# Expert rows written back in token order by indirect stores from the expert stage, and read with plain transfers in the last stage

## The chip, the cores and the metric

The kernel runs on one core of a Trainium2 chip. The metric is the device time of one execution in microseconds (us). Before the change three runs took 1036.33, 1036.86 and 1038.11 us, median 1036.86.

## The reference

128 images of 3x224x224 are cut into 64 patches each, projected to 128 features, joined by a class token and multiplied by a position table. A windowed attention (64 steps back, softmax, a 256x128 output head with a sigmoid) is added, then a mixture of experts with a shared expert and a feed-forward behind it:

```python
h = _L0_tok_ref(x, W, b, class_token, pos_embed)          # 128 x 65 x 128
h = h + _L0_attn_ref(_layernorm(h), W_c)
h = h + _L0_ffn_ref(_layernorm(h), ...)

# in _L0_ffn_ref, E = 16 experts, top 2, D = 128, DH = 512:
h = layer_norm(x, ln_in_g, ln_in_b)
gate = softmax((h @ router_w + router_b) / 0.7)
vals, idx = top_k(gate, 2)
comb = sum(one_hot(idx, E) * vals[..., None], axis=-2)
eh = silu(einsum('bsd,edh->ebsh', h, ew1) + eb1)
ey = einsum('ebsh,ehd->ebsd', eh, ew2) + eb2
mix = einsum('bse,ebsd->bsd', comb, ey)
shared = (silu(h @ sw1 + sb1) @ sw2 + sb2) * 0.25
moe_out = mix + shared
ff_out = silu(layer_norm(moe_out, ...) @ ff_w1 + ff_b1) @ ff_w2 + ff_b2
return x + moe_out + ff_out
```

The last result is 128 x 65 x 128. The two chosen experts of a token are computed only for that token, so its rows have to travel to the expert and back.

## The kernel before

The 8320 tokens lie in 65 tiles of 128; groups of four tiles make 16 groups, and the class tokens are one tile more. Three stages follow one another.

**Stage 1** (to about 500 us) makes patches, attention and routing. TensorE multiplies the patches (`patch`, L1311); for each group VectorE (`body` in `block.vector`, L955) normalises the token rows into `z` (L1025), finds the two experts of each token and a position for each of the two in `posf`, keeps the positions in `pos_all` (L1073) and in `posg` (L1074). GpSimd scatters every row twice into `z_rows` in DRAM by `posg`, one indirect DMA for each tile and choice (`scatter`, L778 to 787). `z_rows` has a fixed space of CAP rows for each expert.

**Tables** (about 505 to 520 us). VectorE works out which expert has tile j of 256 rows (`ejc`) and where its rows begin (`rowj`). It also works out how far each position moves when the results are packed: a comparison over 2080 columns (L1118), a product on GpSimd (L807), and a sum and an addition inside the expert stage (L1166, L1167).

**Stage 2, the experts** (523 to 813 us) runs over j = 0 to 79, tiles of 256 rows. Three orders written out by hand set its work:

- SP (SyncE) issues the loads. For each j from 4 on, `expert_rows` (L449) reads the row number from a table, waits, and loads 256 rows into `zin[j % 4]` (L452); then `expert_weights` (L438) reads the expert's number, loads `w1b[j % 4]` (L441) and `w2b[j % 4]` (L443), 256 KB each. The wait ahead of the rows is for `tin_done`: the transposes of tile j-4 have left the buffer. SP issues in order: a wait ahead of the rows stands ahead of the weights too.
- TensorE (`step2`, L1450) transposes the rows of j+1 (`t_in`, L1424), multiplies tile j with the first weights (`up`, L1435, 12 matmuls) and tile j-1 with the second (`down`, L1446, 16 matmuls in the trace).
- VectorE (`step2`, L1149) splits the transposed rows of j+1 in a high and a low part (`split_rows`, L1145 and L1147), then the first weights of j+2 (`split_w1`, L1138 and L1140), which waits for their load and for the `up` of tile j, then adds the bias to the result of j-1 (`rows_out`, L1131) and signals `yout_ready`. GpSimd then stores `yout` with one plain DMA (`store_y`, L815) into the next 256 rows of `y_rows`. The rows of a DRAM tensor stand in the order of the tiles j, not of the tokens.

```python
def expert_rows(j, n, row=None):
    row = first_row(j) if row is None else row
    sp.wait_ge(tin_done, j - 3) if n >= 4 else None
    sp.dma_start(zin[n % 4], z_rows[...]).then_inc(zin_loaded[n % 4], 16)
```

**Stage 3** (from 813 us) takes the groups q = 0 to 16 (the last has one tile). GpSimd gathers the two expert rows of each token from `y_rows` by `gidx`, one indirect DMA for each tile and choice, 8 to a group (`gather`, L827 to 838), and between them takes the power for the norm (`rstd`, L768 to 770). VectorE copies the indices (`copy_idx`, L1180), adds the rows of the first choice (`mix0`, L1193) and the second (`mix1`, L1204; both L1189), takes statistics (`mix_stats`), normalises (`z_out`, L944) and splits (`h4_low`, L1228). TensorE multiplies the shared expert (`sh_up`, `sh_down`) and the feed-forward (`ff_up`, L1473; `ff_down`, L1508). SP loads `ht3` (L495) and stores the output (L506).

Of the kernel before, what the change touches and what calls it, by code (L numbers as in the profile page):

```python
# [22 lines left out]
U32 = mybir.dt.uint32  # L23
# [46 lines left out]
C_END = C_TILE + 1  # L70
# [11 lines left out]
def constants():  # L82
# [12 lines left out]
    c[:, C_TILE] = np.arange(P)  # L95
    return c


def build(nc, consts, x, tok_w, tok_b, cls_tok, pos, w_c, ln_g, ln_b, r_w, r_b, ew1, eb1, ew2, eb2,
          sw1, sb1, sw2, sb2, f_g, f_b, fw1, fb1, fw2, fb2, out):  # L100
    with ExitStack() as ctx:
# [10 lines left out]
        z_rows = dram("z_rows", [ZROWS, D])  # L112
        y_rows = dram("y_rows", [EXPERT_TILES * EROWS, D])
# [25 lines left out]
        pos_all = sb("pos_all", [P, TILES * TOPK])  # L139
# [22 lines left out]
        zin = [carve(EH * D).rearrange("p (h d) -> p h d", h=EH) for _ in range(4)]  # L162
# [40 lines left out]
        fm = sb("fm", [P, max(4 * GTOK, TILES * TOPK * E)])  # L203
# [4 lines left out]
        past = fm[:, 0:TILES * TOPK * E].rearrange("p (s e) -> p s e", e=E)  # L208
        shift = xs[:, :, :].rearrange("p i s -> p (i s)")[:, 0:TILES * TOPK]
# [3 lines left out]
        z = [tm(f"z{u}") for u in range(2)]  # L213
# [29 lines left out]
        gidx = [sb(f"gidx{u}", [P, GT * TOPK], U32) for u in range(2)]  # L243
# [5 lines left out]
        dsh = sb("dsh", [P, E])  # L249
# [8 lines left out]
        zeros = sb("zeros", [P, EH * D])  # L258
# [5 lines left out]
        def tiles_of(b, w=D):  # L264
# [36 lines left out]
        tail_ready, past_ready, shift_ready, ejt_ready, tej_done = (  # L301
            sem("tail_ready"), sem("past_ready"), sem("shift_ready"), sem("ejt_ready"), sem("tej_done"))
# [10 lines left out]
        idx_ready, sb2q_ready = sem("idx_ready"), sem("sb2q_ready")  # L313
        gathered = [[sem(f"gathered{s}{u}") for u in range(2)] for s in range(TOPK)]
# [55 lines left out]
        def zero_tails(eng, first):  # L370

            eng.wait_ge(tail_ready, 1)
            with eng.Fori(0, E // 8) as e:
                rows = [eng.value_load(tail[0:1, bass.ds(e * 4 + (first + n), 1)], min_val=0, max_val=ZROWS - EROWS)
                        for n in range(4)]
                for row in rows:
                    eng.dma_start(z_rows[bass.ds(row, EROWS)].rearrange("(h p) d -> p h d", p=P), zsrc)\
                       .then_inc(tails_zeroed, 16)
# [5 lines left out]
        def _(sp):  # L384
# [33 lines left out]
            for s in range(2, SPARE_TILES):  # L418
                at = E * CAP + s * EROWS
                sp.dma_start(z_rows[at:at + EROWS].rearrange("(h p) d -> p h d", p=P), zsrc).then_inc(spare_zeroed, 16)  # L420
# [95 lines left out]
            one(step3, GROUPS - 6)  # L516
            store_out(GROUPS - 5)
            load_ht(GROUPS, 0, (GROUPS - 5) * 6 + 12, 1)
            for q in range(GROUPS - 4, GROUPS):
                store_out(q)  # L520
# [239 lines left out]
        def _(pool):  # L760
# [12 lines left out]
            for u in range(2):  # L773
                at = E * CAP + u * EROWS
                pool.dma_start(z_rows[at:at + EROWS].rearrange("(h p) d -> p h d", p=P), zsrc).then_inc(z_free[u], 16)
# [17 lines left out]
            def step(g, k, h):  # L793
# [29 lines left out]
            for k in range(2):  # L823
                pool.wait_ge(y_free[k], 16 * (EXPERT_TILES // 2))


            def gather(q, k, s, nt=GT, lo=0):  # L827

                if lo == 0:
                    if s == 0:  # L830
                        pool.wait_ge(idx_ready, q + 1)
                    if not (isinstance(q, int) and q < 2):
                        pool.wait_ge((mix0_done, mix_done)[s], q - 1)
                    plain(pool)
                for t in range(lo, nt):
                    n = t * TOPK + s
                    pool.indirect_dma_start(gat[k][:, t, s], None, y_rows,  # L837
                                            bass.IndirectOffsetOnAxis(gidx[k][:, n:n + 1], 0)).then_inc(gathered[s][k], 16)

            def norms3(q):  # L840
                rstd(var4_ready, q + 1, rstd1[:, :], var1[:, :], rstd4_ready)

            def step3(q, k, h, b=GT, a=GT):
                if b:
                    gather(q + 2, k, 1, min(b, GT // 2))
                norms3(q + 1)
                if b == GT:
                    gather(q + 2, k, 1, b, GT // 2)
                if a:
                    gather(q + 3, 1 - k, 0, a)  # L850

            gather(0, 0, 0)
            gather(0, 0, 1)
            gather(1, 1, 0)
            norms3(0)
            gather(1, 1, 1)
            gather(2, 0, 0)
            step3(0, 0, 0)
# [718 lines left out]
```

## Time and profile before

| | before |
|---|---|
| median of 3 runs | 1036.86 us |
| the profiled execution's own time | 1037.06 us |
| its span, first to last instruction | 1035.4 us |
| TensorE busy, weight loads | 906.4 us (88%), 744.5 us (72%) |
| VectorE, ScalarE, GpSimd busy | 668.7, 581.1, 452.4 us |
| granted TensorE clock, mean | 0.953 |
| HBM read, written | 150.15 MB, 35.85 MB |

The span is what the profile divides among engines; the time measured from outside is 1.66 us more. An engine's share of the span is a mean over stages that have different limits, so each stage is read by itself. A wait is named after what ended it.

### The profile page before, as it was taken

The page shows a single profiled execution, that of the slowest core. Times are in us where ns is not written, and L with a number is a line of the kernel's source. Part 1 is how long each engine was busy: PE and PEld are TensorE (multiplying, and loading weights), DVE is VectorE, ACT ScalarE, POOL GpSimd, SP SyncE. Part 2 cuts the span into 40 slices and gives each one's busy share as a digit, 9 for nine tenths or more (in the row PEclk, how much of TensorE's full clock was granted, in tenths as well). Part 3 has the DMA queues.
Part 4 walks back from the last instruction along what each step waited for, and adds up shares of the span by engine and source line. Part 5 has one row for each costly group of instructions (what it writes and reads, how often), then busy time and mean ns, then how long its engine had stood idle before and what let it go on. Part 6 is the DMA issues. An engine that isn't in the chain of part 4 may idle for free.

```text
span 1035.4 us, 21771 instructions
## 1 busy us (share of the span) xinstructions
PE 906.4 (88%) x5346; PEld 744.5 (72%) x5346; DVE 668.7 (65%) x2129; ACT 581.1 (56%) x1024; POOL 452.4 (44%) x408
## 2 busy tenths in 40 slices
PE   1899999999999999985158999999999758999986
PEld 1677777777777777763158999999999535555554
DVE  8367788777777777764436666666666255666563
ACT  2556666666666666642135565656555445665654
POOL 6012545454544455543721222212121477777760
PEclk9799999999999999995569999999999989999999
DMA  9977777777777777411386888888888223323321
GB/s 231 243 222 219 213 216 216 217 216 216 218 218 218 220 218 218 129 41 41 116 273 199 245 252 244 249 249 249 245 249 229 77 56 86 87 82 89 91 74 34
DMA packets 208007, 186.39 MB, mean 180 GB/s; under 512 B 16909, under 2 KB 182378, under 8 KB 207722
## 3 DMA queue, kind: packets, MB, share of 16 engines
q1 hardware_dynamic: 192400, 156.82, 53.4%
q0 software_dynamic: 12256, 27.81, 8.2%
q10 hardware_dynamic: 3322, 1.44, 0.6%
q8 instruction: 10, 0.16, 0.1%
q14 instruction: 19, 0.16, 0.0%
HBM read 150.15 MB, written 35.85 MB: 180 GB/s over the span
## 4 chain that ended last, share of the span: by engine, by line
PE 56%; POOL 14%; issue 13%; DVE 10%; DMA 3%; ACT 2%; SPq 1%; DVEq 0%; POOLq 0%; ACTq 0%
PE bank L1311 19%; PE bank L1446 14%; PE bank L1435 11%; POOL region L837 9%; POOL rstd L770 3%; PE bank L1316 3%; PE bank L1424 2%; PE bank L1346 1%; DMA region<-y_rows,gidx 1%; PE bank L1324 1%; DVE region L872 1%; POOL region L364 1%; PE bank L1332 1%; DVE i L1041 1%; PE bank L1388 1%
## 5 line engine op out<-in xcount | busy, mean ns | idle before, releaser
L1311 PE MATMUL bank<-xf,wp 128*128 128x256 f32 x1280 | 313.7, 391 | 1.4 <-ACT xf L569 1.4
L1311 PEld LDWEIGHTS bank<-xf,wp 128*128 128x128 f32 x1280 | 234.3, 190 | 43.4 <-ACT xf L569 1.7
L677 ACT ACTIVATE region<-bank,cols 128x256 f32<-128x256 f32 x320 | 135.3, 478 | 119.4 <-PE bank L1435 119.3
L770 POOL TENSOR_TENSOR rstd<-var,neghalf 128x4 f32<-128x4 f32 (+2 forms) x51 | 92.8, 1820 | 248.4 <-DVE var L953 161.9
L569 ACT ACTIVATE xf<-region 128x1024 f32<-128x1024 f32 x160 | 174.0, 1134 | 3.2 <-PE bank L1311 3.2
L786 POOL DMA_INDIRECT z_rows<-z,posg x130 | 150.6, 1158 | 37.6 <-issue 37.6
L815 POOL DMA_DIRECT2D y_rows<-region x80 | 58.4, 730 | 234.3 <-DVE region L1131 225.3
L1446 PE MATMUL bank<-region 128*128 128x128 f32 x1280 | 156.6, 276 | 0.0
L1446 PEld LDWEIGHTS bank<-region 128*128 128x128 f32 x1280 | 150.9, 193 | 0.0
L837 POOL DMA_INDIRECT region<-y_rows,gidx x130 | 129.7, 997 | 39.8 <-issue 36.9
L1435 PE MATMUL bank<-parts 128*128 128x256 f32 x960 | 136.6, 292 | 3.7 <-DVE parts L1147 2.8
L1435 PEld LDWEIGHTS bank<-parts 128*128 128x128 f32 x960 | 121.8, 193 | 5.0 <-issue 4.3
L872 DVE COPY region<-region 32x1792 f32<-32x1792 f32 x96 | 104.8, 1092 | 13.1 <-DMA region<-in_x 10.2
L1473 PE MATMUL bank<-parts,wparts 128*128 128x512 f32 (+1 forms) x306 | 84.1, 421 | 17.5 <-DVE parts L1228 14.7
L1473 PEld LDWEIGHTS bank<-parts,wparts 128*128 128x128 f32 x306 | 56.8, 195 | 37.8 <-DVE parts L1228 17.5
L698 ACT ACTIVATE region<-bank,cols 128x512 f32<-128x512 f32 (+1 forms) x102 | 66.7, 669 | 25.4 <-PE bank L1473 25.2
L1508 PE MATMUL bank<-region 128*128 128x512 f32 (+1 forms) x136 | 63.7, 574 | 0.0
L1145 DVE CAST parts<-region 128x256 fp32r<-128x256 f32 x80 | 23.8, 297 | 60.5 <-ACT region L667 41.6
L1140 DVE TENSOR_TENSOR parts<-region,parts 128x512 fp32r<-128x512 f32 x80 | 55.4, 692 | 2.7
L1131 DVE TENSOR_TENSOR region<-bank,xf 128x256 f32<-128x256 f32 x80 | 33.9, 424 | 33.4 <-issue 27.1
L1316 PEld LDWEIGHTS bank<-cst,region 128*128 128x128 f32 x195 | 22.9, 142 | 37.9 <-issue 15.9
L667 ACT ACTIVATE region<-bank,cols 128x256 f32<-128x256 f32 x80 | 45.3, 566 | 6.9 <-PE bank L1424 6.9
(173 smaller groups left out, 1175.5 us busy)
## 6 DMA issues: line engine op xcount, KB each, us to landing
region<-in_x SPq DMA_DIRECT2D x384, 196.0 KB
region<-in_L_ffn_ew SPq DMA_DIRECT2D x160, 256.0 KB, 3.5
region<-z_rows SPq DMA_DIRECT2D x80, 128.0 KB, 3.0
y_rows<-region POOLq DMA_DIRECT2D x80, 128.0 KB, 3.2
out<-region SPq DMA_DIRECT2D x65, 64.0 KB
ht_dram<-hT SPq DMA_DIRECT2D x16, 256.0 KB, 3.5
r_dram<-rr SPq DMA_DIRECT2D x16, 256.0 KB, 3.7
region<-ht_dram SPq DMA_DIRECT2D x16, 256.0 KB, 5.4
```

The source lines that it names most:

```text
L569: ins = act.activation(xquad[i].rearrange("p q t j -> p t q j"), src[:, :, 4 * i:4 * i + 4].rearrange("p t (q j) -> p t q j", j=2), ACT.Copy)
L677: act.activation(ehT[n % 2][:, c], bank[1 + c][:, 0:EROWS], ACT.Silu, bias=bias[c])\
L698: act.activation(dst[:, 0:w], bank[b][:, 0:w], ACT.Silu, bias=bias).then_inc(u_used, 1)
L770: pool.tensor_tensor(dst, var, neghalf[:, 0:var.shape[1]], ALU.pow).then_inc(ready, 1)
L786: pool.indirect_dma_start(z_rows, bass.IndirectOffsetOnAxis(posg[k][:, n:n + 1], 0), z[k][:, t], None).then_inc(z_free[k], 16)
L837: pool.indirect_dma_start(gat[k][:, t, s], None, y_rows, bass.IndirectOffsetOnAxis(gidx[k][:, n:n + 1], 0)).then_inc(gathered[s][k], 16)
L872: dve.tensor_copy(dst, src).then_inc(block_moved, 1)
L1311: ins = pe.matmul(out_cols, wp[:, s], cols_in, start=s == 0, stop=s == MAIN - 1)
L1435: ins = pe.matmul(bank[1 + c][:, 0:EROWS], w[n % 2][:, c * P:(c + 1) * P], v[n % 2], start=i == 0, stop=i == len(terms) - 1)
L1446: ins = pe.matmul(bank[5 + n % 2][:, i * P:(i + 1) * P], ehT[n % 2][:, c, i * P:(i + 1) * P], w2b[n % 4][:, c], start=c == 0, stop=c == EC ...
L1473: ins = pe.matmul(dst, w[:, c * P:(c + 1) * P], v[:, 0:nt * P], start=i == 0, stop=i == len(terms) - 1)
L1508: ins = pe.matmul(bank[4][:, 0:nt * P], fw2_t[:, c], ffs[:, c, 0:nt * P], start=c == 0, stop=c == EC - 1)
```

## The change

The result rows of stage 2 go back to token order as they are made, and stage 3 has no indirect transfer left.

- A row of `z_rows` has two numbers more (130 instead of 128 columns): twice its token's number, and its token's first expert. They are written in `body` by two small copies a group; the copy into `pos_all` goes. Pad rows carry numbers that name no token.
- `z_rows` is read as `(p h) d`: each partition gets two neighbouring rows.
- In `rows_out` VectorE compares the row's first expert with the tile's own (`ejb`, broadcast by one matmul ahead of the stage), adds the outcome to twice the token number, and takes the minimum with a spare row's number: two small instructions, the second waiting for the first. `zin` is therefore read until `rows_out` of its tile, and `expert_rows` waits for `yout_ready` instead of `tin_done`.
- `store_y` is two indirect DMAs of 128 rows each into `y_tok`, by `dsti`.
- The packing of the positions goes (L1101, L1102, L1118, L807, L1166, L1167), and so do `copy_idx` and `gather`. SP loads both rows of a whole group with one plain DMA of 512 KB (`load_gat`).

```diff
-        y_rows = dram("y_rows", [EXPERT_TILES * EROWS, D])
+        y_tok = dram("y_tok", [TOPK * TOKENS + 2 * EROWS, D])
...
             def expert_rows(j, n, row=None):
                 row = first_row(j) if row is None else row
-                sp.wait_ge(tin_done, j - 3) if n >= 4 else None
-                sp.dma_start(zin[n % 4], z_rows[bass.ds(row, EROWS)].rearrange("(h p) d -> p h d", p=P))\
+                sp.wait_ge(yout_ready, j - 3) if n >= 4 else None
+                sp.dma_start(zin[n % 4], z_rows[bass.ds(row, EROWS)].rearrange("(p h) d -> p h d", p=P))\
                   .then_inc(zin_loaded[n % 4], 16)
...
+            def load_gat(q, k, nt=GT):
+
+                if not (isinstance(q, int) and q < 2):
+                    sp.wait_ge(mix_done, q - 1)
+                src = y_tok[0:TOPK * TOKENS].rearrange("(p t k) d -> p t (k d)", p=P, k=TOPK)
+                sp.dma_start(gat[k][:, 0:nt].rearrange("p t k d -> p t (k d)"), src[:, bass.ds(q * GT, nt)])\
+                  .then_inc(gat_loaded[k], 16)
+
             def step3(q, k, h):
+                load_gat(q + 4, k)
                 store_out(q)
                 load_ht(q + 5, (k + 5) % 2, q * 6 + 12)
-            for q in range(2, 5):
+            load_ht(2, 0, SC)
+            for k in range(2):
+                sp.wait_ge(y_free[k], 16 * EH * (EXPERT_TILES // 2))
+            for q in range(2):
+                load_gat(q, q)
+            for q in range(3, 5):
                 load_ht(q, q % 2, SC * (q - 1))
+            for q in range(2, 4):
+                load_gat(q, q % 2)
...
-            pool.wait_ge(past_ready, 1)
-            pool.tensor_tensor(past, past, bc(dsh[:, :].unsqueeze(1), [P, TILES * TOPK, E]), ALU.mult)\
-                .then_inc(shift_ready, 1)
...
             def store_y(j, n):
+
                 pool.wait_ge(yout_ready, j + 1)
                 plain(pool)
-                pool.dma_start(y_rows[bass.ds(j * EROWS, EROWS)].rearrange("(h p) d -> p h d", p=P), yout[n % 2])\
-                    .then_inc(y_free[n % 2], 16)
+                for i in range(EH):
+                    pool.indirect_dma_start(y_tok, bass.IndirectOffsetOnAxis(dsti[n % 2][:, i:i + 1], 0),
+                                            yout[n % 2][:, i], None).then_inc(y_free[n % 2], 16)
...
-            def gather(q, k, s, nt=GT, lo=0):
...
+            for q in range(2):
+                norms3(q)
+            with pool.Fori(2, GROUPS + 1) as q:
+                norms3(q)
...
                 normalise(z[k], h2, mv2, rstd2[:, GT:2 * GT], nt).then_inc(z_ready, 1)
+                dve.tensor_copy(z[k][:, 0:nt, D:D + 1], cst[:, bass.ds(tile + C_TOK, nt)].unsqueeze(2))
...
+                dve.tensor_copy(z[k][:, 0:nt, D + 1:ZW], i8[:, 0:nt, 0:1])
...
-                dve.tensor_copy(pos_all[:, bass.ds(slot, nk)], posf[:, 0:nk])
...
                 if n > 1:
-                    dve.wait_ge(y_free[n % 2], h_ * 16)
+                    dve.wait_ge(y_free[n % 2], h_ * (16 * EH))
+
+                dve.scalar_tensor_tensor(out=dstf[n % 2][:, :].unsqueeze(2), in0=zin[n % 4][:, :, D + 1:ZW],
+                                         scalar=ejb[:, bass.ds(j, 1)], in1=zin[n % 4][:, :, D:D + 1],
+                                         op0=ALU.is_equal, op1=ALU.add).then_inc(dstf_ready, 1)
+                dve.wait_ge(dstf_ready, j + 1)
+                dve.tensor_tensor(dsti[n % 2][:, :], dstf[n % 2][:, :],
+                                  cst[:, C_CAP + n % 2 * EH:C_CAP + (n % 2 + 1) * EH], ALU.min)
                 dve.wait_ge(down_done, j + 1)
                 dve.tensor_tensor(yout[n % 2], bank[5 + n % 2][:, 0:EROWS].rearrange("p (h d) -> p h d", h=EH),
                                   bc(bias.unsqueeze(1), [P, EH, D]), ALU.add).then_inc(yout_ready, 1)
...
-            dve.wait_ge(shift_ready, 1)
-            tlink(dve.tensor_reduce(shift[:, :], past, AX.X, ALU.add))
-            tlink(dve.tensor_tensor(pos_all[:, :], pos_all[:, :], shift[:, :], ALU.add))
...
+            pe.matmul(bank[7][:, 0:EXPERT_TILES], ones[:, :], ejd[:, :], start=True, stop=True).then_inc(ejb_done, 1)
```

SP in the loop of stage 2, one tile, before. A row is the line, the instruction, what it writes and reads, and what it waits for; `region<-z_rows` is `zin`, `region<-in_L_ffn_ew` are the weights.

```order
L447 TENSOR_LOAD rowj
L447 ISA x2
L451 REGISTER_ALU
L452 ISA [waits tin_done]
L452 DMA region<-z_rows 128x2x128
L439 REGISTER_ALU
L439 TENSOR_LOAD ejc
L439 ISA x2
L441 ISA [waits w1l_ready]
L441 DMA region<-in_L_ffn_ew 128x512
L443 DMA region<-in_L_ffn_ew 128x4x128 [waits down_done]
```

The same after the change:

```order
L453 TENSOR_LOAD rowj
L453 ISA x2
L457 REGISTER_ALU
L458 ISA [waits yout_ready]
L458 DMA region<-z_rows 128x260
L445 REGISTER_ALU
L445 TENSOR_LOAD ejc
L445 ISA x2
L447 ISA [waits w1l_ready]
L447 DMA region<-in_L_ffn_ew 128x512
L449 DMA region<-in_L_ffn_ew 128x4x128 [waits down_done]
```

The order is the same; the first of the three waits is now for `yout_ready`, and both weight loads still stand behind it.

VectorE in the same loop after the change, from the split of the weights of one tile (`parts`) to the result of the tile three before it (`region<-bank,xf`). Before, the same stretch had neither the row on `dstf` nor that on `dsti`.

```order
L1133 CAST parts<-region 128x512 [waits w1_loaded2]
L1134 REGISTER_ALU
L1135 TENSOR_TENSOR parts<-region,parts 128x512 [waits w1h_ready]
L1114 ISA
L1114 TENSOR_LOAD ejc
L1114 ISA x2
L1117 ISA
L1119 REGISTER_ALU [waits y_free1]
L1119 SCALAR_TENSOR_TENSOR dstf<-region,ejb 128x2
L1123 TENSOR_TENSOR dsti<-dstf,cst 128x2 [waits dstf_ready]
L1126 ISA [waits down_done]
L1126 TENSOR_TENSOR region<-bank,xf 128x256
```

The two new instructions stand between the split and the result whose signal SP now waits for.

## Rows read from the trace of the kernel before

**Rows 1.** The page's busy tenths in 40 slices of 25.9 us.

```profile
PE   1899999999999999985158999999999758999986
...
POOL 6012545454544455543721222212121477777760
```

**Rows 2.** By stage: stretch, length, busy us of each engine, clock, DMA.

```profile
core 0: us, PE busy (x) PEld busy (x) DVE busy (x) ACT busy (x) POOL busy (x), PEclk, DMA share, GB/s
25.00:440.00 415.00, 395.39 (x2030) 317.56 (x2031) 305.40 (x1074) 266.16 (x368) 182.25 (x128) 0.99 0.75 214
...
560.00:780.00 220.00, 220.00 (x1918) 219.80 (x1917) 142.22 (x321) 131.18 (x336) 46.65 (x64) 1.00 0.83 246
...
844.35:985.00 140.65, 128.84 (x489) 78.91 (x487) 83.96 (x299) 85.15 (x127) 110.63 (x109) 0.99 0.31 86
```

**Rows 3.** Timeline of stage 2: start us, us, engine, line; idle before and its releaser.

```profile
651.36 0.39 SPq L452 DMA_DIRECT2D region<-z_rows  x1
...
652.58 0.36 SPq L441 DMA_DIRECT2D region<-in_L_ffn_ew  x1
...
653.72 0.42 DVE L1131 TENSOR_TENSOR region<-bank,xf 128x256 f32<-128x256 f32 x1 [0.68 <-issue]
...
655.61 0.43 DVE L1138 CAST parts<-region 128x512 fp32r<-128x512 f32 x1 [0.20 <-DMA region<-in_L_ffn_ew]
...
656.97 0.43 DVE L1131 TENSOR_TENSOR region<-bank,xf 128x256 f32<-128x256 f32 x1 [0.21 <-issue]
```

**Rows 4.** Timeline: VectorE signals a result, and SP's issue that waits for it.

```profile
855.72 0.68 DVE L1240 TENSOR_TENSOR region<-bank,region 128x512 f32 x1
...
856.72 4.08 SPq L506 DMA_DIRECT2D out<-region  x4
```

**Rows 5.** Issue to landing: weights L441 in 560:780 us, the first alone, scatters L786.

```profile
DMA to landing us min/median/max: 2.7/3.3/4.1
...
DMA to landing us min/median/max: 3.0/3.0/3.0
...
DMA to landing us min/median/max: 3.0/3.7/4.7
```

**Rows 6.** Group of L1131 by line, 560 to 780 us.

```profile
L1131 DVE TENSOR_TENSOR region<-bank,xf 128x256 f32<-128x256 f32 x64 | 27.2, 424 | 23.6 <-issue 23.6
```

**Rows 7.** Timeline of the tables: two small VectorE instructions, the second waiting for the first.

```profile
507.15 0.17 DVE L1106 TENSOR_REDUCE ejt<-cmp 128x1 f32<-128x16 f32 x1
507.36 0.17 DVE L1107 TENSOR_TENSOR cmp<-cmp,nt 128x16 f32<-128x16 f32 x1
```

**Rows 8.** Timeline: `rows_out` of tiles 0, 76 and 79.

```profile
538.67 0.42 DVE L1131 TENSOR_TENSOR region<-bank,xf 128x256 f32<-128x256 f32 x1 [0.35 <-issue]
...
805.20 0.42 DVE L1131 TENSOR_TENSOR region<-bank,xf 128x256 f32<-128x256 f32 x1
...
812.80 0.42 DVE L1131 TENSOR_TENSOR region<-bank,xf 128x256 f32<-128x256 f32 x1 [1.36 <-PE bank L1446]
```

**Rows 9.** GpSimd's gathers by line, 840 to 1000 us.

```profile
L837 POOL DMA_INDIRECT region<-y_rows,gidx x110 | 109.9, 999 | 32.0 <-issue 31.7 <-DVE gidx L1181 0.3
```

**Rows 10.** Timeline of stage 3: last store, `mix1` of 0, `ff_up` of 0, 1, 14.

```profile
813.99 0.72 POOL L815 DMA_DIRECT2D y_rows<-region  x1 [1.06 <-DVE region L1131]
...
829.22 1.14 DVE L1189 SCALAR_TENSOR_TENSOR region<-region,w_all 128x128 f32<-128x128 f32 x4 [2.29 <-DMA region<-y_rows,gidx]
...
838.23 4.71 PE L1473 MATMUL bank<-parts,wparts 128*128 128x512 f32 x12 [2.26 <-DVE parts L1228]
...
853.69 3.02 PE L1473 MATMUL bank<-parts,wparts 128*128 128x512 f32 x12 [0.51 <-DVE parts L1228]
...
1009.52 3.03 PE L1473 MATMUL bank<-parts,wparts 128*128 128x512 f32 x12 [0.87 <-DVE parts L1228]
```

**Rows 11.** Chain: `up` early in stage 2 and late (start us, us).

```profile
530.54 2.90 PE bank L1435 x12
...
804.36 1.44 PE bank L1435 x12
```

More of the change, by code:

```diff
@@ L69 @@
 C_ID, C_MASK, C_CLS, C_KEEP, C_IOTA, C_PREF, C_BASE, C_TILE = 0, 128, 192, 193, 194, 210, 338, 354
-C_END = C_TILE + 1
+C_TOK, C_NONE = C_TILE + 1, C_TILE + 1 + TILES
+C_CAP = C_NONE + 2
+C_END = C_CAP + 2 * EH
+ZW = D + 2
 V_EB1, V_EB2 = 0, E * EC
@@ L95, in constants @@
     c[:, C_TILE] = np.arange(P)
+    c[:, C_TOK:C_TOK + TILES] = TOPK * (np.arange(P)[:, None] * TILES + np.arange(TILES)[None])
+    c[:, C_NONE] = 2 * TOPK * TOKENS
+    c[:, C_NONE + 1] = -1
+    c[:, C_CAP:C_CAP + 2 * EH] = TOPK * TOKENS + np.arange(P)[:, None] * 2 * EH + np.arange(2 * EH)[None]
     return c
@@ L161, in build @@
         w2b = [carve(W).rearrange("p (c d) -> p c d", c=EC) for _ in range(4)]
-        zin = [carve(EH * D).rearrange("p (h d) -> p h d", h=EH) for _ in range(4)]
+        zin = [carve(EH * ZW).rearrange("p (h d) -> p h d", h=EH) for _ in range(4)]
         h2T = [carve(EROWS) for _ in range(2)]
@@ L212, in build @@
         h2 = tm("h2")
-        z = [tm(f"z{u}") for u in range(2)]
+        z = [sb(f"z{u}", [P, GT, ZW]) for u in range(2)]
         rr = tm("rr")
@@ L242, in build @@
         posg = [sb(f"posg{u}", [P, GT * TOPK], U32) for u in range(2)]
-        gidx = [sb(f"gidx{u}", [P, GT * TOPK], U32) for u in range(2)]
+        dsti = [sb(f"dsti{u}", [P, EH], U32) for u in range(2)]
+        dstf = [sb(f"dstf{u}", [P, EH]) for u in range(2)]
         cnt = sb("cnt", [P, E])
@@ L248, in build @@
         nti = sb("nti", [P, E], I32)
-        dsh = sb("dsh", [P, E])
+        ejd = sb("ejd", [P, EXPERT_TILES], BF16)
         one_e = sb("one_e", [P, E])
@@ L312, in build @@
         ht_loaded = [sem(f"ht_loaded{u}") for u in range(2)]
-        idx_ready, sb2q_ready = sem("idx_ready"), sem("sb2q_ready")
-        gathered = [[sem(f"gathered{s}{u}") for u in range(2)] for s in range(TOPK)]
+        sb2q_ready, dstf_ready = sem("sb2q_ready"), sem("dstf_ready")
+        gat_loaded = [sem(f"gat_loaded{u}") for u in range(2)]
         fw_parts, h4l_ready, mix0_done = sem("fw_parts"), sem("h4l_ready"), sem("mix0_done")
@@ L376, in zero_tails @@
                 for row in rows:
-                    eng.dma_start(z_rows[bass.ds(row, EROWS)].rearrange("(h p) d -> p h d", p=P), zsrc)\
+                    eng.dma_start(z_rows[bass.ds(row, EROWS)].rearrange("(p h) d -> p h d", p=P), zsrc)\
                        .then_inc(tails_zeroed, 16)
@@ L822, in _ @@
                     store_y(i * 2 + n, n)
-            for k in range(2):
-                pool.wait_ge(y_free[k], 16 * (EXPERT_TILES // 2))
-            def gather(q, k, s, nt=GT, lo=0):
[L829 to L838, printed above, removed]
             def norms3(q):
                 rstd(var4_ready, q + 1, rstd1[:, :], var1[:, :], rstd4_ready)
[L843 to L858, printed above, removed]
-            groups(pool, 1, GROUPS - 3, step3)
-            step3(GROUPS - 3, 1, GROUPS // 2 - 2, a=1)
-            step3(GROUPS - 2, 0, GROUPS // 2 - 1, b=1, a=0)
-            step3(GROUPS - 1, 1, GROUPS // 2 - 1, b=0, a=0)
+            for q in range(2):
+                norms3(q)
+            with pool.Fori(2, GROUPS + 1) as q:
+                norms3(q)
         @block.vector
@@ L882, in _ @@
                 dve.memset(buf[:, :], 1.0)
-            dve.memset(rstd2[:, :], 1.0).then_inc(memset_done, 1)
+            dve.memset(rstd2[:, :], 1.0)
+            dve.wait_ge(ld_id, 16)
+            dve.tensor_copy(zsrc[:, :, D:ZW], bc(cst[:, C_NONE:C_NONE + 2].unsqueeze(1), [P, EH, 2])).then_inc(memset_done, 1)
             dve.wait_ge(pads_zeroed, 1)
@@ L959, in body @@
                 slot = r * nk - nk if nt == GT else PATCH_TILES * TOPK
+                tile = r * GT - GT if nt == GT else PATCH_TILES
                 def link(ins):
@@ L1188, in add_rows @@
                     w = w_all[:, bass.ds(q * (GT * TOPK) + (t * TOPK + s), 1)]
-                    ins = dve.scalar_tensor_tensor(out=moe[:, t], in0=gat[k][:, t, s], scalar=w,
+                    ins = dve.scalar_tensor_tensor(out=moe[:, t], in0=gat[k][:, t, TOPK - 1 - s], scalar=w,
                                                    in1=tsh[:, t] if s == 0 else moe[:, t], op0=ALU.mult, op1=ALU.add)
@@ L1244, in ht_low, with step3 @@
                 dve.tensor_tensor(htl[:, 0:nt * P], ht3[k][:, 0:nt * P], hth[:, 0:nt * P], ALU.subtract).then_inc(htl_ready, 1)
-            def step3(q, k, h_, out=GT, m1=GT, m2=GT, m3=GT, sh3=GT):
+            def step3(q, k, h_, out=GT, m1=GT, m2=GT, sh3=GT):
                 if m1:
@@ L1285, in _ @@
             groups(dve, 1, GROUPS - 3, step3)
[L1286 to L1289 removed]
+            step3(GROUPS - 3, 1, GROUPS // 2 - 2, sh3=1)
+            step3(GROUPS - 2, 0, GROUPS // 2 - 1, m2=1, sh3=0)
+            step3(GROUPS - 1, 1, GROUPS // 2 - 1, m1=1, m2=0, sh3=0)
+            step3(GROUPS, 0, GROUPS // 2, m1=0, m2=0, sh3=0)
             out3(GROUPS, 1)
@@ L1340, in t_zz @@
                 pe.wait_ge(z_ready, g + 1)
-                transposes(lambda t: t5[:, t * P:(t + 1) * P], lambda t: z[k][:, t], nt, t5_done)
+                transposes(lambda t: t5[:, t * P:(t + 1) * P], lambda t: z[k][:, t, 0:D], nt, t5_done)
             def gates(g, k, nt=GT):
```

47 lines of the change are left out of this document (16 added, 31 removed).

## The prediction

> **What bounds the kernel now.** I read the busy tenths of the page first, then the busy times by stage, the timeline of a few tiles of the expert stage with the DMA queue's issues among them, and last the timeline where stages meet. The tenths [rows 1] show TensorE at nine tenths in stage 1 and in the expert stage, with a dip between them, and again near nine in the last stage, where GpSimd is at seven tenths. The stages in numbers [rows 2]: from 560 to 780 us TensorE is busy for all of its 220.00 us, so nothing else ends last there. These are 64 tiles, 3.44 us each. In the last stage 12 groups take 140.65 us, 11.72 us each, and TensorE is busy for 128.84 of it, 10.74 us a group. GpSimd is what ends last there: a group has eight gathers, each 1.00 us and 0.29 us of gap behind it [rows 9], 10.3 us, and the power for the norm between them. So TensorE stands only 1 us a group below GpSimd.
>
> What matters most for this change is how close to the bound the expert stage's loads come. In rows 3 the reader sees the first weights of a tile X issued by SP at 652.58 us, and VectorE's cast of them waiting for their landing until 655.61 us: 3.03 us from issue to use. Between lies 653.72 us, the result (`rows_out`) of tile X-4, and behind the cast, at 656.97, that of X-3. SP issued these weights 1.1 us before the result of X-4 had even begun. They could be that early since nothing on SP waited for it.
>
> **The new wait.** The change puts SP's wait for `yout_ready` of tile X-4 ahead of the rows of X, and the weights of X stand behind the rows in the same queue. On VectorE the split of X's weights stands ahead of `rows_out` of X-3. That closes a ring: the result of X-4, SP, the load of X's weights, their split, the result of X-3, and so on, one turn for each tile. TensorE isn't in it, and nothing can overlap two turns, since each begins with the signal that ends the last. The length of a turn, L, from rows:
>
> - signal to SP's issue of the rows: VectorE's result that ends at 856.40 us is followed by SP's store at 856.72 [rows 4], 0.32 us with the address work. Between nothing and 0.32 I take 0.20, nearer the measured one, as the address is worked out ahead of the wait here;
> - from the issue of the rows to that of the weights, with the reading of the expert's number between: 652.58 - 651.36 = 1.22 us [rows 3];
> - landing of the weights: 2.7, median 3.3 us under full traffic, 3.0 us for the first of all, which meets little [rows 5]. The traffic per us will be about half, so I take 3.0;
> - from the start of the cast to the end of the result: 657.40 - 655.61 = 1.79 us where the gap ahead of the result was 0.21 us [rows 3]; its mean is 23.6 / 64 = 0.37 [rows 6], so 1.95 us;
> - the two new instructions ahead of the result: small ones that wait for each other start 0.21 us apart [rows 7], so 0.4 us for both (0.2 if the first hides in the reading of the expert's number, 0.6 if each adds address work).
>
> L = 0.20 + 1.22 + 3.0 + 1.95 + 0.4 = 6.77 us, against 3.44 before. Its ends: 0 + 1.22 + 2.7 + 1.79 + 0.2 = 5.91, and 0.32 + 1.22 + 3.3 + 1.95 + 0.6 = 7.39.
>
> Tiles 4 to 79 have the wait, so there are 76 turns, from the result of tile 0 to that of tile 76. Before, these stand at 538.67 and 805.20 us [rows 8]. Now the later one stands at 538.7 + 76 x 6.77 = 1053.2 us, **248 us later**. From there to the result of 79 I leave the 7.6 us of before: 1060.8 us.
>
> The Trainium skill, DMA: Bandwidth & Descriptors, Rules for kernel authors, says to issue a DMA early and wait for its semaphore late; this change does the reverse for the weights. Its section Anatomy of one DMA fits 2.0 us and 1 us for each 436 KB (for GpSimd's DMAs): an estimate of 2.6 us for the landing, L = 6.37 and a kernel 30 us shorter than I forecast. The trace's shortest landing is 2.7 us [rows 5], so the row is taken.
>
> **What else the expert stage gets.** GpSimd's store becomes two indirect issues, 2 x 1.29 us by the gathers [rows 9]: 2.6 us, inside 6.77. The buffer must be free two turns later: 1.19 us to the start (812.80 to 813.99 [rows 8, 10]), 1.29 us to the second issue, 3.7 us landing [rows 5] make 6.2 us, inside 13.5. Of the address sums that went, the addition and the comparison were beside waits of the start or fall into the ring's idle time: nothing. Their effect before is inside the 805.20 of the old kernel, and my sum doesn't use it.
>
> **Stage 1 and tables.** Two copies of a few columns a group come, one goes: 0.2 us a group on VectorE, busy for 305 of 415 us where TensorE is busy for 395 [rows 2]. They are hidden; uncovered they would cost 17 x 0.2 = 3.4 us. The scatters carry 520 instead of 512 bytes a row, the DMA share is 0.75 [rows 2], nothing on GpSimd's path waits for their landing but the last. I take nothing, at most 3 us. The two small steps that leave the tables, 0.4 us, stand against the new matmul and copy: nothing.
>
> **Last stage.** From the last result to the end it took 1035.4 - 812.80 = 222.6 us. Four pieces:
>
> - to the first `ff_up`, 25.4 us before (812.80 to 838.23 [rows 8, 10]). Now: 1.19 us to GpSimd's start, 1.29 to the second issue, 3.0 landing (the shortest scatter [rows 5], traffic is low), 0.2 to SP, and the 512 KB load, for which I take 4.4 us, between the 3.3 us of a load of half its size [rows 5] and 5.5: 10.1 us. The first half of the mix takes 1.14 as the second does, so the second begins at 11.2 us, where it began at 16.4 (829.22 [rows 10]). From there to `ff_up` 9.0 us as before: 20.2 us;
> - group 0 to group 1, 15.5 us before [rows 10], with gathers late; I take 12.5;
> - 13 groups to that of q = 14, 155.8 us before. Without gathers TensorE is the bound: 10.74 us busy and a little idle, 11.0 each: 143.0 us. The bounds are 10.7 and 12.0, no gain;
> - the end, 25.9 us, unchanged.
>
> Together 201.6 us, **21 us less**. Its bounds are 0 and 30.
>
> **The sum.** 1060.8 + 201.6 = 1262.4 us of span; the profiled execution took 1.66 us beside its span and was 0.2 us over the median, so 1263.9 us.
>
> **Rivals.**
>
> 1. *Not slower: the ring never closes.* If the wait is met when SP comes to it, L has no say and only the 21 us remain: 1036.9 - 21 = 1016 us. For it: the buffers are four deep. Against: in rows 3 SP issued the rows of X at 651.36, and the signal of X-4 would have been given at 654.14, 2.8 us later. With 748.0 + 76 L as the span (538.7 + 7.6 + 201.6 and the ring), the kernel is as fast as before at L = 3.77 us. The landing alone leaves 0.8 us for everything else. Chance 3%.
> 2. *TensorE at 1.2 GHz, its lower level.* In each turn its work is 1.44 for `up`, 1.79 for `down` and the transposes, about 3.44 of 6.77 us, and it waits for the rows. At that level, after the dip in rows 1, `up` took 2.90 us, where it takes 1.44 [rows 11], and a tile takes twice 3.44 = 6.9 us. TensorE's order puts the transposes of X ahead of `up` of X-1, so it waits for the rows of X as well, and could itself need 7.2 us a turn: 76 x 0.4 = 33 us more, 1297. For it: after long waits the early `up` ran at that rate. Against: an engine with 6.9 us of work is busy again. Chance 14%. The Trainium skill, TensorE: Matmul & The Clock Gate, Part 1, has an array that stood idle run at half its clock; by it this rival's 1297 us would be the time.
> 3. *The last stage gives nothing.* TensorE, 1 us a group below GpSimd, and the chain from norm to split may hold 12.0 us a group and the start gain little: 1264 + 21 = 1285 us. For it: the mix waits for TensorE's transposes too. Chance 8%.
>
> **How the numbers follow.** The forecast has 75%, the three rivals 3, 14 and 8. The range takes the ends of L, 5.91 and 7.39: 65 us below and 47 above. An end needs all its terms together, so I take 55 below and, as the second and third rival lie above, 46 above: 1209 to 1310. A measurement of this kernel tells about 0.2% from no change. Faster by more has the 3% of the first rival, the same 1% for a ring that just reaches 3.77 us, slower 96%.
>
> **What would show it.** Right: the results (L1126) of neighbouring tiles 6 to 7.4 us apart; the cast of the first weights waiting for its DMA in nearly every tile, 1.5 us or more; the rows issued 0.1 to 0.3 us behind each result; TensorE busy for about half of the stage. In the last stage no `DMA_INDIRECT`, `ff_up` about 11 us apart. Wrong: results 3.5 us apart, or SP's issue well ahead of the result. If the results are 7.2 us apart and the matmuls of `up` take 2.9 us, the second rival holds; if the turn is another, the landing or the stretch from cast to result will show by how much.

## The result and the profile after

The changed kernel takes 1232.42 us, median of 8 runs (1230.44 to 1234.99), against 1037.83 us beside it: ratio 1.1877, 95% interval 1.1863 to 1.1892. It is slower by 195 us. The profiled execution has a span of 1234.2 us and took 1236.01 us, 3.6 us over the median; what follows is measured against its span.

The page's busy tenths after the change, 30.9 us a slice (the page's rows of before are [rows 1]):

```profile
PE   1999999999999994166666766667667667899997
...
POOL 5013554454555543512233332223333222111110
PEclk8999999999999996579888899898898888899999
DMA  9999777777777710564444444444444443233321
```

TensorE falls from nine tenths to six in the expert stage, which now lasts from the 18th slice to the 34th, and GpSimd from seven tenths to one in the last stage. By stage, with the same columns as [rows 2]:

```profile
25.00:440.00 415.00, 393.36 (x2027) 316.64 (x2028) 305.69 (x1087) 265.94 (x368) 180.41 (x128) 0.99 0.80 214
560.00:1000.00 440.00, 294.94 (x2070) 280.71 (x2070) 174.96 (x483) 144.67 (x362) 132.67 (x139) 0.90 0.47 134
1044.00:1184.00 140.00, 132.49 (x510) 82.72 (x509) 92.65 (x323) 89.33 (x134) 18.67 (x13) 0.98 0.31 91
```

Stage 1 reads like before. In the expert stage TensorE is busy for 67% of the time instead of all of it. The results of tiles 0, 76 and 79 (L1126; those of before are [rows 8]):

```profile
539.67 0.42 DVE L1126 TENSOR_TENSOR region<-bank,xf 128x256 f32<-128x256 f32 x1
...
1022.56 0.42 DVE L1126 TENSOR_TENSOR region<-bank,xf 128x256 f32<-128x256 f32 x1
...
1030.25 0.42 DVE L1126 TENSOR_TENSOR region<-bank,xf 128x256 f32<-128x256 f32 x1
```

76 turns take 482.89 us, 6.35 us each; before it was 266.53 us, 3.51 each (3.46 without the 6.92 us at tile 3). One turn in the timeline of VectorE and SP:

```profile
704.48 0.42 DVE L1126 TENSOR_TENSOR region<-bank,xf 128x256 f32<-128x256 f32 x1
...
705.07 0.35 SPq L458 DMA_DIRECT2D region<-z_rows  x1
...
706.23 0.34 SPq L447 DMA_DIRECT2D region<-in_L_ffn_ew  x1
...
709.05 0.43 DVE L1133 CAST parts<-region 128x512 fp32r<-128x512 f32 x1 [3.20 <-DMA region<-in_L_ffn_ew]
709.51 0.69 DVE L1135 TENSOR_TENSOR parts<-region,parts 128x512 fp32r<-128x512 f32 x1
710.47 0.22 DVE L1119 SCALAR_TENSOR_TENSOR dstf<-region,ejb 128x2 f32<-128x2 f32 x1 [0.26 <-issue]
710.72 0.16 DVE L1123 TENSOR_TENSOR dsti<-dstf,cst 128x2 uint32<-128x2 f32 x1
710.84 0.42 DVE L1126 TENSOR_TENSOR region<-bank,xf 128x256 f32<-128x256 f32 x1
```

The reader can walk round the ring: the result ends at 704.90, SP issues the rows 0.17 us later and the weights 1.16 us after that, VectorE stands idle for 3.20 us until they have landed, and the next result ends at 711.26. In [rows 3] the same cast waited 0.20 us. The waits of the stage, 560 to 1000 us (who waited, for whom, total us, times, longest):

```profile
DVE parts L1133 <- DMA region<-in_L_ffn_ew: 189.7, 55, 3.7
...
PE bank L1407 <- DMA region<-z_rows: 146.0, 68, 2.9
DVE parts L1133 <- PE bank L1418: 50.2, 14, 3.7
```

### The profile page after: what moved, and what is told of

The parts are those of the page before. It is cut to its first block, busy times and chain, and to the rows that moved or that the text cites. A ratio compares the mean times of both kernels' runs of the same rounds, so it can differ in the third digit from the quotient of the medians.

```text
span 1234.2 us, 21700 instructions
## 1 busy us (share of the span) xinstructions
PE 963.2 (78%) x5347; PEld 789.0 (64%) x5347; DVE 688.4 (56%) x2287; ACT 584.3 (47%) x1024; POOL 413.3 (33%) x357
## 4 chain that ended last, share of the span: by engine, by line
PE 43%; DMA 19%; DVE 14%; issue 9%; SPq 6%; DVEq 4%; ACT 2%; POOL 2%; ACTq 0%; POOLq 0%
PE bank L1293 17%; DMA region<-in_L_ffn_ew 14%; PE bank L1456 6%; PE bank L1491 5%; PE bank L1298 5%; DVEq L1114 3%; DVE region L1126 3%; DMA region<-z_rows 3%; DVE parts L1133 3%; PE bank L1469 2%; SPq L445 2%; SPq L458 2%; PE bank L1418 2%; DVE dstf L1119 1%; DMA region<-in_x 1%
## 5 line engine op out<-in xcount | busy, mean ns | idle before, releaser
L701 ACT ACTIVATE region<-bank,cols 128x256 f32<-128x256 f32 x320 | 138.4, 476 | 331.7 <-PE bank L1418 331.6
L835 POOL DMA_INDIRECT y_tok<-region,dsti x160 | 153.4, 959 | 364.1 <-DVE region L1126 336.7
L1133 DVE CAST parts<-region 128x512 fp32r<-128x512 f32 x80 | 34.1, 427 | 262.3 <-DMA region<-in_L_ffn_ew 202.1
L1407 PE MATMUL bank<-cst,region 128*128 128x128 f32 x160 | 38.1, 323 | 177.6 <-DMA region<-z_rows 177.6
L1429 PE MATMUL bank<-region 128*128 128x128 f32 x1280 | 171.8, 292 | 0.0
L1429 PEld LDWEIGHTS bank<-region 128*128 128x128 f32 x1280 | 168.2, 212 | 0.0
L1418 PE MATMUL bank<-parts 128*128 128x256 f32 x960 | 161.9, 328 | 2.2 <-DVE parts L1135 1.1
L1418 PEld LDWEIGHTS bank<-parts 128*128 128x128 f32 x960 | 144.5, 227 | 4.7 <-DVE parts L1142 1.5
L1407 PEld LDWEIGHTS bank<-cst,region 128*128 128x128 f32 x160 | 17.3, 151 | 192.5 <-issue 164.2
L691 ACT ACTIVATE region<-bank,cols 128x256 f32<-128x256 f32 x80 | 45.0, 562 | 8.2 <-PE bank L1407 8.2
L1298 PEld LDWEIGHTS bank<-cst,region 128*128 128x128 f32 x195 | 23.0, 141 | 33.7 <-issue 16.9
```

Source lines behind the costliest of these rows:

```text
L701: act.activation(ehT[n % 2][:, c], bank[1 + c][:, 0:EROWS], ACT.Silu, bias=bias[c])\
L835: pool.indirect_dma_start(y_tok, bass.IndirectOffsetOnAxis(dsti[n % 2][:, i:i + 1], 0), yout[n % 2][:, i], None).then_inc(y_free[n % 2], 16)
L1298: ins = pe.transpose(dst(t), src(t), ident)
L1418: ins = pe.matmul(bank[1 + c][:, 0:EROWS], w[n % 2][:, c * P:(c + 1) * P], v[n % 2], start=i == 0, stop=i == len(terms) - 1)
L1429: ins = pe.matmul(bank[5 + n % 2][:, i * P:(i + 1) * P], ehT[n % 2][:, c, i * P:(i + 1) * P], w2b[n % 4][:, c], start=c == 0, stop=c == EC ...
```

## The experiments

Two theories stood against each other. The ring: the time is the length of the closed way result, SP, weights, split, result, once for each tile. The rival: what the change does to the transfers (520-byte rows, two indirect stores a tile) slows the stage. Experiments 1, 3, 4, 5 and 6 were run once each; the runs of the changed kernel, the profiled one among them, lie within 5.6 us of each other, so a difference of a few us in these five says little.

**1. The wait alone, in the kernel before.** Nothing else of the change is in it.

```diff
-                sp.wait_ge(tin_done, j - 3) if n >= 4 else None
+                sp.wait_ge(yout_ready, j - 3) if n >= 4 else None
```

> The kernel before with one line of the change: SP's wait ahead of the rows is for yout_ready instead of tin_done. By the ring: the turn measured in the changed kernel, 6.35 us, less the two small instructions (0.4 us), so results 5.95 us apart and 1037 + 76 x (5.95 - 3.51) = about 1223 us. By the rival (the slowness comes from the 520-byte rows or the indirect stores, not from the wait): within a few us of 1037.

Measured: 1216.87 us, beside 1036.46 of before. Its timeline:

```profile
700.70 0.36 SPq L441 DMA_DIRECT2D region<-in_L_ffn_ew  x1
...
703.55 0.43 DVE L1138 CAST parts<-region 128x512 fp32r<-128x512 f32 x1 [3.57 <-DMA region<-in_L_ffn_ew]
...
705.03 0.42 DVE L1131 TENSOR_TENSOR region<-bank,xf 128x256 f32<-128x256 f32 x1 [0.32 <-issue]
...
705.62 0.39 SPq L452 DMA_DIRECT2D region<-z_rows  x1
706.83 0.36 SPq L441 DMA_DIRECT2D region<-in_L_ffn_ew  x1
```

The turns are 5.90 us. One line makes 180 us, with plain stores and 512-byte rows, so the rival has fallen as the main cause. It isn't gone altogether. The turns of the changed kernel are 0.46 us longer than these, 35 us in 76 turns: 0.28 us of it lies between the cast and the result, where the two new instructions stand, and 0.20 us between the issue of the weights and their cast (the table under experiment 4). Whether the wider rows or the indirect stores make these 0.20 us, some 15 us in all, was not tried apart. So of the 199 us between the two profiled spans (195 between the medians) 180 are the wait, 35 the rest of the change in the ring and 2 the two ends of the stage, less 18 that the last stage gives back.

**2. Destinations worked out early.** The two small instructions leave `rows_out`; they stand behind it and serve the tile whose rows were split in the same step. `dsti` gets four buffers, and SP waits for them instead of for the result.

```diff
-                sp.wait_ge(yout_ready, j - 3) if n >= 4 else None
+                sp.wait_ge(dest_ready, j - 3) if n >= 4 else None
...
-        dsti = [sb(f"dsti{u}", [P, EH], U32) for u in range(2)]
+        dsti = [sb(f"dsti{u}", [P, EH], U32) for u in range(4)]
...
                     rows_out(j - 1, n - 1, q * 2 + (n - 1) // 2)
+                if not static or j + 1 < EXPERT_TILES:
+                    dest(j + 1, n + 1)
```

> The changed kernel, but the destinations of a tile's rows are worked out one step after its rows were split, right behind the result of the tile two before, into four buffers, and SP waits for that instead of for the result. By the ring: no ring is left, the expert stage runs at TensorE's 3.44 us a tile again, and the last stage keeps its gain (222.6 - 204.0 = 18.6 us): about 1019 us, below both kernels. By the rival (row width or indirect stores slow the stage): results over 4 us apart and over 1060 us. If the two indirect stores free the result's buffer late (6.2 us against two tiles, 6.9 us), a few us are lost, up to 1030.

Measured: 1013.33 us, ratio to before 0.9776 (0.9751 to 0.9800), so it is faster than both kernels, by about 2% against the one before. Its expert stage, same columns as above, and one line of its waits in the same stretch:

```profile
560.00:780.00 220.00, 218.50 (x1899) 217.23 (x1898) 159.23 (x444) 129.61 (x333) 128.88 (x127) 1.00 0.83 245
...
DVE region L1119 <- DMA y_tok<-region,dsti: 5.5, 6, 1.7
```

TensorE is the bound again, with the wide rows and all 160 indirect stores in place; GpSimd is busy for 129 of 220 us. VectorE waits six times for a store to free the result's buffer (in two later profiles, those of experiment 7 and of its comparison, about 20 times and 15 us in all), but TensorE idles for 1.5 of 220 us only. The turns average 3.49 us. The 6 us below what was expected are 3 us in the last stage (201.0 us from the result of 79, where 204.0 were taken from the changed kernel; why that profile was longer is shown below) and 3 us ahead of it: tile 0 stands at 537.18 us, 1.5 us earlier than before, and the turn into tile 3, from which the address sums have gone, takes 4.91 instead of 6.92 us.

**3. Weights ahead of the wait.** In the changed kernel SP issues the weights of a tile before its rows.

```diff
-                expert_rows(j, n)
                 expert_weights(j, n)
+                expert_rows(j, n)
```

> The changed kernel with one swap: SP issues the weights of a tile ahead of its rows, so that only the rows stand behind the wait. By the ring through the weights: it is cut, what is left is a ring through the rows that turns once in two tiles (0.17 to SP, 2.1 landing, 2.3 to the transposed rows, 2.95 to the result, 7.5 us), so 3.8 us a tile and about 1046 us. By the rival that any load behind the result costs a full turn: no change, 1232 us.

Measured: 1051.42 us, turns of 4.00 us a tile. So the swap of two lines gives back 181 of the 195 us. The waits, 560 to 800 us:

```profile
DVE parts L1140 <- ACT region L691: 58.2, 57, 1.7
...
PE bank L1407 <- DMA region<-z_rows: 20.9, 33, 1.7
...
DVE parts L1133 <- DMA region<-in_L_ffn_ew: 2.7, 6, 0.8
```

The wait for the weights, 189.7 us in 440 in the changed kernel, is down to 2.7 in 240; TensorE waits for rows, and VectorE for the rows that ScalarE takes out of the transposes. That is the wider ring through the rows: two tiles a turn, 8.0 us where 7.5 were expected. SP still issues the rows 0.17 us behind the result for 57 of the 60 tiles whose rows it loads between 560 and 800 us. The other means there are 2.52 us from that issue to the first transpose, 2.33 to the split of the transposed rows and 2.93 to the end of the result. Against the expected 2.1, 2.3 and 2.95 the rows' landing is what was short: its median is 2.16 us, but it takes up to 3.2.

**4. Both numbers read ahead of the wait.**

```diff
-                expert_rows(j, n)
-                expert_weights(j, n)
+                row = first_row(j)
+                ex = expert_of(j)
+                expert_rows(j, n, row)
+                expert_weights(j, n, ex)
```

> The changed kernel, but SP reads the expert's number of a tile ahead of the wait as well, so that between the rows' issue and the weights' there is no reading. By the ring: the stretch of 1.16 us becomes about 0.45 us (as between the two weight loads), results 5.65 us apart, 1232 - 76 x 0.70 = about 1179 us. If the stretch isn't on the path: 1232 us.

Measured: 1193.97 us, turns of 5.82 us: 0.53 us less a turn instead of 0.70, and 38 us less in all instead of 53. Averages over the turns between 600 and 800 us, from the end of a result over the starts of the two issues and of the cast to the end of the next result:

```
                        to SP   rows to weights   weights to cast   cast to result   sum
changed kernel          0.17    1.17              2.86              2.15             6.35
1, wait alone           0.17    1.21              2.66              1.87             5.91
4, numbers first        0.18    0.54              2.98              2.16             5.86
5, one copy more        0.17    1.17              2.86              2.40             6.60
```

The stretch fell by 0.63 us, nearly the 0.70 expected, and the landing took 0.12 us more: the weights now follow the rows at 0.54 us instead of 1.17, and in single turns they took up to 3.54 us. What is taken out of a ring in one place came back in part in the next.

**5 and 6. One copy of 0.43 us more on VectorE**, between the split and the result, in the changed kernel and, as control, at the same place in the kernel before. The copy goes into a tile that nobody reads.

```diff
+                dve.tensor_copy((xh, vp)[n % 2][:, :, :], h2[:, :, :])
```

> The changed kernel with one copy of 128 x 512 numbers (0.43 us by the cast of the same size, into a tile that nobody reads) on VectorE between the split of the weights and the result. By the ring: every turn longer by 0.43 to 0.5 us, 76 turns, so 33 to 38 us more, about 1268 us. By a rival in which VectorE has spare time in each tile (it is busy for 2.5 of 6.35 us): no change, 1232 us.

> The kernel before with the same copy at the same place, as the control. No ring there, VectorE is busy for 2.2 of 3.44 us: 80 copies of 0.43 us, within 3 us of 1037. If VectorE's time counts by itself, up to 34 us more.

Measured: 1251.68 us, 19 more than the changed kernel where 33 to 38 were expected, and 1037.59 us, 0.7 more than before beside it. So VectorE's time counts in the ring and not outside it, though it is idle for 60% of the stage in the changed kernel and for a third before. Of 0.43 us the ring took only 0.25 in the stretch of the table, and 0.21 over all 76 turns. The timeline shows why:

```profile
710.42 0.69 DVE L1136 TENSOR_TENSOR parts<-region,parts 128x512 fp32r<-128x512 f32 x1
711.23 0.43 DVE L1118 COPY xh<-h 128x512 f32<-128x512 f32 x1
711.58 0.21 DVE L1120 SCALAR_TENSOR_TENSOR dstf<-region,ejb 128x2 f32<-128x2 f32 x1
```

Behind the split the changed kernel had a gap of 0.20 us on average (0.26 in the turn above) in front of the instruction that writes `dstf`. VectorE's sequencer reads the expert's number while the split still runs (in that turn from 709.63 to 709.93 us, and the split ends at 710.20); what follows on the number and the address of the `dstf` instruction make the gap. Now 0.11 us of it is left in front of the copy, the address is worked out while the copy runs, and the `dstf` instruction starts at 711.58, 0.35 us after the copy's start and 0.08 before its recorded end. 0.11 + 0.34 - 0.20 is the 0.25. The expectation had added the copy to the whole gap.

**7. The start of the last stage.** This came from the term of the sum that was forecast too short, the start of the last stage (below). In the kernel of experiment 2 VectorE does the second half of group 0's mix, its statistics and the norm's sums ahead of the split for the third shared group.

```diff
             mix0(0, 0, 0)
-            ht_low(2, 0)
             mix1(0, 0, 0)
             mix_stats(0)
             norm(0)
+            ht_low(2, 0)
             z_out(0)
```

> The kernel of e2_early_dest with one order changed at the start of the last stage: VectorE does the second half of group 0's mix, its statistics and the norm's sums ahead of the split of the third shared group (ht_low of 2), instead of behind it. If the first ff_up is late because the second half of the mix stands behind that split (3.2 us of waiting at 820 to 824 us in e2_early_dest), the first ff_up comes 3 us earlier and the kernel takes 3 us less than e2_early_dest beside it. If TensorE's shared-expert work of groups 0 to 2 sets that start, no change.

> The kernel of e2_early_dest once more on the same chip, to have the difference to e7_mix_first measured there: about 0.977 of the kernel before.

Measured on one chip: 1007.75 us (1006.12 to 1009.75) and 1013.19 us (1012.00 to 1015.31), ratios to before 0.9733 (0.9718 to 0.9747) and 0.9787 (0.9773 to 0.9801). 5.4 us, where 3 were expected. Experiment 2's start, then this one's:

```profile
819.44 1.12 DVE L1181 SCALAR_TENSOR_TENSOR region<-region,w_all,bank 128x128 f32<-128x128 f32 x4 [2.02 <-DMA region<-y_tok]
...
823.18 0.69 DVE L1235 TENSOR_TENSOR parts<-region,parts 128x512 fp32r<-128x512 f32 x1 [2.62 <-ACT parts L751]
823.79 1.13 DVE L1181 SCALAR_TENSOR_TENSOR region<-region,w_all 128x128 f32<-128x128 f32 x4
...
832.45 4.85 PE L1460 MATMUL bank<-parts,wparts 128*128 128x512 f32 x12 [2.33 <-DVE parts L1219]
```

```profile
820.95 1.12 DVE L1181 SCALAR_TENSOR_TENSOR region<-region,w_all,bank 128x128 f32<-128x128 f32 x4 [1.78 <-DMA region<-y_tok]
...
822.11 1.14 DVE L1181 SCALAR_TENSOR_TENSOR region<-region,w_all 128x128 f32<-128x128 f32 x4
...
830.72 3.01 PE L1460 MATMUL bank<-parts,wparts 128*128 128x512 f32 x12 [2.47 <-DVE parts L1219]
```

With both rows of a token in one transfer the second half of the mix had nothing to wait for, and it waited 3.2 us behind a split that waited for ScalarE. Counted from the result of tile 79 (809.67 and 811.39 us) the first `ff_up` comes at 22.8 and at 19.3 us: 3.5 us earlier. In these two profiles the rest is TensorE's clock: the 12 matmuls take 4.85 us in the one and 3.01 in the other, 1.8 us. The transposes ahead of them had waited 3.67 us for the normalised rows in the one and not at all in the other. All nine traces with the old order have these 12 matmuls slow (4.39 to 5.49 us), and experiment 7 has one trace, so that the order cures this each time isn't shown. The start also varies by the clock from one execution to the next: in the profile of experiment 2's kernel taken beside this one, the first `ff_up` stands at 26.0 us instead of 22.8, with a granted clock of 0.50 from 813 to 817 us. The 5.4 us are therefore best read from the medians of five runs each, whose ranges don't overlap.

## Why the prediction was right

It named 1263.9 us with 1209 to 1310 as its range, and slower with 96%; the median is 1232.4. Against the span: forecast 1262.4, measured 1234.2, 28.2 us less. By the steps of the prediction:

- **The new wait.** Right, and it is the main cause: experiment 1 shows it without the rest of the change, 3 and 2 cut the ring and get the time back. The first rival (the ring never closes) has fallen: SP issued the rows 0.16 to 0.17 us after each result.
- **The length of a turn** was forecast as 6.77 us and measured as 6.35. To SP: 0.20, measured 0.17. Rows to weights: 1.22, measured 1.17. Landing with what lies behind it: 3.0, measured 2.86. From cast to result with the two new instructions: 2.35, measured 2.15. The last two are most of the error. I had taken the landing of the kernel's first weights; under the ring it is 2.8 us (median), at 134 GB/s instead of 246. And I had added the mean gap of 0.37 us ahead of the result, which belongs to the old kernel: there VectorE's reading of the expert's number took 0.30 to 0.81 us, in experiment 1 0.30 to 0.32, and the gap is 0.29 us. The whole effect of the two instructions is 0.28 us (2.15 against 1.87 in experiment 1), not 0.4. 76 x 0.42 = 32 us too much; 3.5 us that were too little in the items below stand against it.
- **The rest of the expert stage.** Tile 0 at 539.67 instead of 538.7, tiles 76 to 79 in 7.69 us instead of 7.6. The stores stay inside the turn, as forecast: inside the 76 turns VectorE never waits for the result's buffer (it does for tiles 78 and 79, 2.7 and 1.7 us, within the 7.69). The sum had no term for what wider rows and indirect stores do to the landing of the weights; experiment 1 shows 0.20 us a turn for the two together, but it was inside the 3.0 us taken for the landing.
- **Stage 1.** Hidden: TensorE 393 of 415 us, as before. The DMA share rose from 0.75 to 0.80 at the same 214 GB/s, with the 520-byte scatters.
- **The last stage.** Forecast 201.6 us from the result of 79, measured 203.95. Its steps in the profile after (what stood there before is in [rows 10]), with TensorE's work for the second shared group among them:

```profile
1033.86 3.78 PE L1469 MATMUL bank<-region 128*128 128x512 f32 x4 [0.78 <-ACT region L722]
...
1036.18 0.83 SPq L520 DMA_DIRECT2D region<-y_tok  x2
...
1039.71 2.90 PE L1456 MATMUL bank<-parts,wparts 128*128 128x512 f32 x6 [0.18 <-issue]
...
1040.05 1.12 DVE L1177 SCALAR_TENSOR_TENSOR region<-region,w_all,bank 128x128 f32<-128x128 f32 x4 [0.44 <-DMA region<-y_tok]
...
1047.25 1.13 DVE L1177 SCALAR_TENSOR_TENSOR region<-region,w_all 128x128 f32<-128x128 f32 x4
...
1055.72 5.08 PE L1456 MATMUL bank<-parts,wparts 128*128 128x512 f32 x12 [2.33 <-DVE parts L1215]
...
1133.13 2.99 PE L1456 MATMUL bank<-parts,wparts 128*128 128x512 f32 x12
...
1143.93 3.00 PE L1456 MATMUL bank<-parts,wparts 128*128 128x512 f32 x12
```

  SP issues the two loads of 512 KB at 1036.18 and the mix begins at 9.8 us (1040.05 - 1030.25), forecast 10.1. The first `ff_up` stands at 25.5 us, forecast 20.2: this step was wrong. I let the second half of the mix follow the first at once and did not ask what stood between them on VectorE; it began 7.2 us later. In experiment 7, where it follows at once, the first `ff_up` stands at 19.3 us. About 3 of the 5.3 us too many are TensorE's clock in this one execution. The granted clock was 0.50, its lower level, from 1036 to 1040 us; experiment 5 has the same last stage, and the same stretch of it at full clock:

```profile
1052.12 1.98 PE L1470 MATMUL bank<-region 128*128 128x512 f32 x4 [0.78 <-ACT region L722]
...
1056.17 1.62 PE L1457 MATMUL bank<-parts,wparts 128*128 128x512 f32 x6 [0.63 <-issue]
```

  There, and in experiment 3, the first `ff_up` stands at 22.4 us and the stage takes 201.3. That this is so near the forecast of 201.6 is in part luck: the start costs 2.2 us more than forecast and the step to group 1 another 0.7, and the 13 groups after it 3.3 us less (139.7 against 143.0; they are 10.8 us apart, forecast 11.0, with TensorE busy for 132 of 140 us). The third rival, that this stage gives nothing, fell too: it gave 18.6 us of the 21 in this execution.
- **The second rival**, TensorE at 1.2 GHz, has a part in it. The clock was 0.90 in the expert stage. The transposes and `up` of two neighbouring turns, and of a later one:

```profile
700.92 0.43 PE L1407 MATMUL bank<-cst,region 128*128 128x128 f32 x2 [0.94 <-DMA region<-z_rows]
701.14 1.70 PE L1418 MATMUL bank<-parts 128*128 128x256 f32 x12
...
707.39 0.43 PE L1407 MATMUL bank<-cst,region 128*128 128x128 f32 x2 [2.77 <-DMA region<-z_rows]
707.62 2.15 PE L1418 MATMUL bank<-parts 128*128 128x256 f32 x12
...
1012.96 0.69 PE L1407 MATMUL bank<-cst,region 128*128 128x128 f32 x2 [2.64 <-DMA region<-z_rows]
1013.30 2.79 PE L1418 MATMUL bank<-parts 128*128 128x256 f32 x12
```

  The engine goes back and forth between its two levels, and in 14 of 69 turns the cast waited last for `up` and not for the weights. The turns were never near 7.2 us but for one of 6.91; between 6.10 and 6.60 otherwise. The Trainium skill, TensorE: Matmul & The Clock Gate, Part 1, lets an array that was idle run at half its clock. This trace agrees with it in part of the turns, after waits of 2.6 and 2.8 us for the rows. It cost little: the 14 turns in which the cast waited last for `up` average 6.43 us, the other 55 6.35, so about 1 us in all. In most turns the ring doesn't go through TensorE's work.

## What to carry to other kernels

Before a buffer's release is moved to a later event, follow the issuing queue: what else stands behind that wait, and does the event itself need one of those loads. If so the stage runs at the latency round that ring, here 6.35 us for work of 3.44, although every pool has several buffers and the engines look idle. A faster VectorE alone could not cure it: without all of its 2.15 us the turn would still be 4.2. What cured it was a cut: put the loads that don't need the wait ahead of it (two lines swapped gave 181 us), or work out early the little that keeps the buffer (the destinations, 4 bytes a row), after which the indirect stores cost next to nothing and their gain in the last stage is left, 2.2% of the kernel, and 2.7% with experiment 7. Depth might cure it too, and was not tried: with a fifth row buffer SP would wait for the result of X-5, one turn would serve two tiles, and 6.35 / 2 is 3.2 us, an estimate below TensorE's 3.44.

## What the hardware showed that I had not expected

- The landing of a load changed with what stood shortly ahead of it. 256 KB of weights landed in 2.8 us (median) 1.17 us behind 130 KB of rows, and in 2.95 us when they followed at 0.54 us, with up to 3.54 us to their use. In experiment 1 they landed in 2.6 us; there the rows were 128 KB in 512-byte pieces 1.21 us ahead, and the stores were plain, so which of these made it shorter stays open. The 130 KB of rows landed in 2.0 to 2.2 us, 512 KB in 3.7 (median). The Trainium skill, DMA: Bandwidth & Descriptors, Anatomy of one DMA, fits 2.0 us and 1 us for each 436 KB, for GpSimd's DMAs; by it an estimate for these three sizes is 2.3, 2.6 and 3.2 us. SP's loads here agree for the first two within 0.3 us; the third took 0.5 us more.
- SP's reading of one number between two issues costs 0.63 us when it stands behind a wait (1.17 against 0.54 us), though the profile shows 0.27 us for the load of the number itself. On VectorE the same reading took 0.30 to 0.81 us in the kernel before, at 246 GB/s, and 0.30 to 0.32 at 134.
- An instruction added to VectorE in front of one that waits for its own address work costs less than its duration: 0.25 of 0.43 us.
- TensorE's clock at the start of the last stage differs between executions of one kernel: 22.8 and 26.0 us to the first `ff_up` in two profiles of experiment 2's kernel, with a granted clock of 0.50 for some us in the later one. A step of a few us there needs more than one profile.
